# Nine 16-bit products in place of one 32-bit matmul for the edge weight in the first sweep of a graph network

**Profiler page.** One profiled execution on the slowest core, in us unless ns is written; L12 is line 12 of the kernel. 1 busy time (PEld: TensorE's weight loads), 2 busy tenths in 40 slices (PEclk: granted clock), 3 DMA queues, 4 the chain that ended last, 5 costly groups with the idle time before them and its releaser, 6 DMA issues. The chain is left out here.

```text
span 5749.0 us, 84179 instructions
## 1 busy us (share of the span) xinstructions
PE 3139.9 (55%) x16319; PEld 2337.8 (41%) x16319; DVE 2301.4 (40%) x4133; ACT 1225.1 (21%) x2253; POOL 3639.8 (63%) x3810
## 2 busy tenths in 40 slices
PE   1248888888668887245454542333333443333335
PEld 0235555555456666244444442333333333333333
DVE  3324444444556665245555554222222222222224
ACT  0012222222234443123222221111111111111111
POOL 2267777776611014777777774777777767777776
PEclk9578988888889998677777775555555655555556
DMA  9869999999379996334343433455554444455453
GB/s 241 291 194 295 297 298 291 289 296 284 103 238 315 308 315 174 73 102 113 102 113 101 113 107 91 132 131 131 132 131 132 121 117 132 131 132 132 131 132 105
DMA packets 783639, 1015.30 MB, mean 177 GB/s; under 512 B 160497, under 2 KB 492202, under 8 KB 780170
## 3 DMA queue, kind: packets, MB, share of 16 engines
q0 software_dynamic: 134688, 301.60, 21.8%
q10 hardware_dynamic: 306588, 390.09, 20.3%
q1 hardware_dynamic: 342232, 322.26, 18.8%
HBM read 580.89 MB, written 433.03 MB: 176 GB/s over the span
## 5 line engine op out<-in xcount | busy, mean ns | idle before, releaser
L1115 POOL DMA_INDIRECT gath<-sender_table,src_cols x1664 | 1570.0, 944 | 576.5 <-issue 381.2
L1284 DVE TENSOR_TENSOR_SCAN scan<-meta,scan,bank 128x512 f32<-128x512 bf16 x624 | 798.4, 1279 | 1814.7 <-DVEq L1281 1813.1
L1170 PE MATMUL bank<-ident,gath 128*128 128x128 f32 x1664 | 464.1, 434 | 1277.0 <-DMA gath<-sender_table,src_cols 1277.0
L1474 POOL DMA_INDIRECT gath<-attention_table,src_cols x832 | 810.0, 974 | 262.9 <-issue 190.2
L1115 POOL DMA_INDIRECT gath<-joint_table,src_cols x832 | 788.9, 948 | 276.2 <-issue 200.9
L1170 PEld LDWEIGHTS bank<-ident,gath 128*128 128x128 f32 x1664 | 297.7, 217 | 1443.0 <-DMA gath<-sender_table,src_cols 1443.0
L1233 ACT ACTIVATE rows<-bank 128x512 f32<-128x512 f32 x624 | 372.6, 597 | 1993.9 <-ACTq L1231 1916.5
L1195 PE MATMUL bank<-ident,scan 128*128 128x128 f32 x2496 | 579.2, 378 | 4.5 <-PEq L1193 4.5
L1195 PEld LDWEIGHTS bank<-ident,scan 128*128 128x128 f32 x2496 | 479.6, 206 | 142.6 <-issue 142.6
L743 POOL DMA_INDIRECT gath<-scan_rows,end_i x147 | 142.8, 971 | 584.9 <-ACTq L1402 541.0
L1269 DVE TENSOR_SCALAR same<-rank,rank_cols 128x128 f32<-128x128 uint8 x832 | 188.8, 302 | 404.7 <-DVEq L1267 384.3
(11 more groups left out here) (246 smaller groups left out, 4438.4 us busy)
## 6 DMA issues: line engine op xcount, KB each, us to landing
scan_rows<-rows ACTq DMA_DIRECT2D x624, 256.0 KB
recv<-receiver_rows SPq DMA_DIRECT2D x416, 256.0 KB
attention_scan_rows<-rows ACTq DMA_DIRECT2D x208, 264.0 KB
receiver_rows<-gath ACTq DMA_DIRECT2D x26, 2048.0 KB, 11.6
factor_rows<-gath ACTq DMA_DIRECT2D x208, 256.0 KB
gath<-factor_rows SPq DMA_DIRECT2D x208, 256.0 KB
scan_rows<-rows SPq DMA_DIRECT2D x208, 256.0 KB
meta<-edge_meta ACTq DMA_DIRECT2D x416, 128.0 KB
```

Of the source, the lines that this page charges most:

```text
L1115: pool.indirect_dma_start(out=landed[s][:, c, 0:width], out_offset=None, in_=table[:, :], in_offset=bass.IndirectOffsetOnAxis(ap=src_cols[ ...
L1170: ins = pe.transpose(b[:, c * P:(c + 1) * P], g[:, c, 0:F], ident[:, :])
L1284: chain(v.tensor_tensor_scan(scan[s % 2][:, :], go_on, src, scan[1 - s % 2][:, EB - 1:EB], ALU.add if expands else ALU.mult, ALU.max if ex ...
L1474: pool.indirect_dma_start(out=gath[s][:, c, :], out_offset=None, in_=att_d[:, :], in_offset=bass.IndirectOffsetOnAxis(ap=src_cols[:, t:t + ...
```

**Timings so far.**

| | before |
|---|---|
| time, median of 3 (lowest to highest) | 5750.02 us (5741.09 to 5753.91) |
| the profiled execution, time / span | 5750.84 us / 5749.0 us |
| busy in the span: PE, PEld, DVE, ACT, POOL | 3139.9, 2337.8, 2301.4, 1225.1, 3639.8 us |
| mean granted TensorE clock of the span | 0.707 of full speed |
| the weight matmul (L1175), first to last start | 386.0 to 1455.4 us |
| DMA engines, 500 to 1400 us | 263.53 MB, mean 293 GB/s |

**Task.**

```python
# layer 0: h (6250, 128), w (106250,), W1 (257, 128), W2 (128, 128)
msg_in = jnp.concatenate([h[src], h[dst], w[:, None]], axis=1)
msg = jax.nn.relu(msg_in @ W1 + b1) @ W2 + b2
agg = jax.ops.segment_max(msg, dst, num_segments=n)
...
return jax.nn.relu(jnp.concatenate([h, agg], axis=1) @ U1 + c1) @ U2 + c2
# x = layernorm(x + layer(x, ...)) after each of the four layers
# layers 1 to 3: relation messages, attention with 4 heads, mean aggregation twice
```

**Change tried.** The preparation loads the edge weights into SBUF as 128 x 832 f32 (the end zeroed) and splits them into three bf16 parts by rounding, subtracting and rounding again; the row of W1 is split likewise. Each of the three weight parts is written to three rows of a 9 x EP bf16 table in HBM. The three parts of the W1 row go to HBM and come back three times, to make a 9 x 128 tile in which row 3i+j holds part j, beside part i of the edge weights. In the sweep the load of a block's weights is 9 x 512 bf16 (9 KB) in place of 1 x 512 f32 (2 KB), into tiles of its own, and one bf16 matmul with 9 rows of contraction takes the place of the f32 one with one row. The rest of the sweep is as it was.

```diff
--- before.py
+++ after.py
@@ -103,7 +103,7 @@
         meta_d = dram("edge_meta", [3, EP], BF16)
         rank_d = dram("edge_rank", [1, EP], U8)
 
-        weight_d = dram("edge_weight_padded", [1, EP])
+        weight_d = dram("edge_weight_parts", [9, EP], BF16); w1w_d = dram("weight_row_parts", [3, F], BF16)
         dst_d = dram("dst_rows", [T, P])
         last_dst_d = dram("tile_last_dst", [1, T])
         last_first_d = dram("tile_last_first", [1, T], BF16)
@@ -134,7 +134,7 @@
         inv_deg = sb("inv_deg", [P, NT])
         eps = sb("eps", [P, 1])
 
-        w1 = sb("w1", [P, 2, F]); w1w = sb("w1w", [1, F]); b1 = sb("b1", [P, 1])
+        w1 = sb("w1", [P, 2, F]); w1w = sb("w1w", [1, F]); w1w_parts = sb("w1w_parts", [1, 3, F], BF16); w1w_nine = sb("w1w_nine", [9, F], BF16); b1 = sb("b1", [P, 1])
         w2 = sb("w2", [P, F]); b2 = sb("b2", [P, F])
         u1 = sb("u1", [P, 2, F]); c1 = sb("c1", [P, 1]); u2 = sb("u2", [P, F]); c2 = sb("c2", [P, F])
         wm = sb("wm", [P, 2, F]); bm = sb("bm", [P, 1]); wc = sb("wc", [P, 2, F]); bc = sb("bc", [P, 1])
@@ -166,7 +166,7 @@
         small = sb("small", [P, 16, P])
         em, weight_em, sum_em, factor_c = ([small[:, 4 * b + i, :] for b in range(2)] for i in range(4))
         max_in, below_c, drop_c, weight_c, sum_in, left_c, sum_c, hold_c = (small[:, 8 + i, :] for i in range(8))
-        wrow = [small[0:1, 4 * s:4 * s + 4, :].rearrange("p a b -> p (a b)") for s in range(SLOTS)]
+        wrow = [sb(f"wrow{s}", [9, EB], BF16) for s in range(SLOTS)]
         max_c = sb("max_c", [P, P + 1])
         score_o = [sb(f"score_o{s}", [P, CT, HEADS]) for s in range(2)]; first_scores = sb("first_scores", [P, TC, HEADS])
         score_in = [sb(f"score_in{b}", [P, STRETCH, CT * HEADS]) for b in range(2)]; low_c = sb("low_c", [P, P]); send_c = sb("send_c", [P, P])
@@ -266,6 +266,8 @@
             goes, bar, first_b = (carve("x", [TC, P], BF16) for _ in range(3))
             rank_b = carve("x", [TC, P], U8)
             begins = carve("x", [TC, P])
+            weights_f = psb("weights_f", [P, EP // P])
+            weight_parts = carve("x", [3, EP // P], BF16)
             dst_f, src_f, rank_f = carve("gath", [TC, P]), carve("gath", [TC, P]), carve("gath", [TC, P])
             zeros = carve("gath", [EP * F // P // (2 * NG)])
             lasts, junk = carve("gath", [T]), (carve("gath", [T]), small[:, :, :].rearrange("p a b -> p (a b)")[:, 0:T])
@@ -299,6 +301,8 @@
             wm_in = psem("wm_in"); fac_in = [psem(f"fac_in{s}") for s in range(SLOTS)]
             fac_last = same[0]; fac_last_ready = psem("fac_last_ready")
             fac_turned = psem("fac_turned"); fac_tab = psem("fac_tab")
+            weights_loaded = psem("prep_weights_loaded"); parts_ready = psem("prep_parts_ready"); row_parts_ready = psem("prep_row_parts_ready")
+            row_parts_out = psem("prep_row_parts_out"); row_parts_in = psem("prep_row_parts_in")
             facT = psem("facT"); fac_bank_free = psem("fac_bank_free")
             fac_stored = [psem(f"fac_stored{s}") for s in range(2)]
 
@@ -321,6 +325,11 @@
                             first = (c * P + lo - 1) * P
                             sp.dma_start(prev_r[lo:lo + n, c:c + 1],
                                          a["dst"][first:first + n * P].rearrange("(p k) -> p k", k=P)[:, P - 1:P]).then_inc(loaded, 16)
+                    per = EP // P
+                    sp.wait_ge(parts_ready, 1)
+                    sp.sem_inc(parts_ready, -1)
+                    sp.dma_start(weights_f[0:E // per, :], a["edge_weight"][0:E // per * per].rearrange("(p k) -> p k", k=per)).then_inc(weights_loaded, 16)
+                    sp.dma_start(weights_f[E // per:E // per + 1, 0:E % per], a["edge_weight"][E - E % per:E].rearrange("(p k) -> p k", p=1)).then_inc(weights_loaded, 16)
                     sp.dma_start(wm[:, :, :], a["L1_gnn_Wm"].rearrange("(t p) n -> p t n", p=P)).then_inc(wm_in, 16)
                     for t, src in ((w1[:, 0, :], a["L0_gnn_W1"][0:F, :]), (w1[:, 1, :], a["L0_gnn_W1"][F:2 * F, :]),
                                    (w1w[:, :], a["L0_gnn_W1"][2 * F:2 * F + 1, :]),
@@ -361,8 +370,18 @@
                         sp.dma_start(rank_d[0, at].rearrange("(p k) -> p k", k=P), rank_b[0:n, c, :]).then_inc(written, 16)
                         with nc.allow_non_contiguous_dma("one word of each tile"):
                             sp.dma_start(last_first_d[0, c * P:c * P + n].rearrange("(p o) -> p o", o=1), first_b[0:n, c, P - 1:P]).then_inc(written, 16)
-                    sp.dma_start(weight_d[0:1, E:EP], zeros[0:1, 0:EP - E]).then_inc(written, 16)
-                    sp.dma_start(weight_d[0, 0:E].rearrange("(p k) -> p k", k=1250), a["edge_weight"].rearrange("(p k) -> p k", k=1250)).then_inc(written, 16)
+                    sp.wait_ge(parts_ready, 1)
+                    sp.sem_inc(parts_ready, -1)
+                    for i in range(3):
+                        for j in range(3):
+                            sp.dma_start(weight_d[3 * i + j, :].rearrange("(p k) -> p k", p=P), weight_parts[:, i, :]).then_inc(written, 16)
+                    sp.wait_ge(row_parts_ready, 1)
+                    sp.sem_inc(row_parts_ready, -1)
+                    sp.dma_start(w1w_d[:, :].rearrange("(o j) f -> o j f", o=1), w1w_parts[:, :, :]).then_inc(row_parts_out, 16)
+                    sp.wait_ge(row_parts_out, 16)
+                    sp.sem_inc(row_parts_out, -16)
+                    for i in range(3):
+                        sp.dma_start(w1w_nine[3 * i:3 * i + 3, :], w1w_d[:, :]).then_inc(row_parts_in, 16)
 
                     sp.wait_ge(start_out, 1)
                     sp.sem_inc(start_out, -1)
@@ -371,9 +390,11 @@
                     sp.wait_ge(start_written, 32)
                     sp.sem_inc(start_written, -32)
                     sp.dma_start(end_t[:, :], start_d[0, 1:NP + 1].rearrange("(t p) -> t p", p=P)).then_inc(end_in, 16)
-                    sp.wait_ge(written, 16 * (5 * TC + 2))
-                    sp.sem_inc(written, -(16 * (5 * TC + 2)))
-
+                    sp.wait_ge(written, 16 * (5 * TC + 9))
+                    sp.sem_inc(written, -(16 * (5 * TC + 9)))
+
+                    sp.wait_ge(row_parts_in, 48)
+                    sp.sem_inc(row_parts_in, -48)
                     sp.wait_ge(scores_ready, 1)
                     sp.sem_inc(scores_ready, -1)
                     sp.wait_ge(weights_in, 16 * 18)
@@ -485,6 +506,8 @@
 
                     chain(v.memset(zeros[:, :], 0.0))
                     v.sem_inc(zero_ready, 1)
+                    chain(v.memset(weights_f[:, :], 0.0))
+                    v.sem_inc(parts_ready, 1)
                     chain(v.memset(fac_last[:, :, :], 0.0))
                     v.sem_inc(fac_last_ready, 1)
                     chain(v.memset(x_nm[:, N // P:NT, :], 0.0))
@@ -529,6 +552,13 @@
                         v.sem_inc(turned, -1)
                         v.tensor_copy(src_cols[:, c * P:c * P + n], bank[c % 2][:, 0:n])
                         v.tensor_copy(rank_cols[:, c * P:c * P + n], bank[c % 2][:, P:P + n]).then_inc(turn_free, 1)
+                    v.wait_ge(weights_loaded, 32)
+                    v.sem_inc(weights_loaded, -32)
+                    for i in range(3):
+                        chain(v.tensor_copy(weight_parts[:, i, :], weights_f[:, :]))
+                        if i < 2:
+                            chain(v.tensor_tensor(weights_f[:, :], weights_f[:, :], weight_parts[:, i, :], ALU.subtract))
+                    v.sem_inc(parts_ready, 1)
                     v.wait_ge(ident_done, 2)
                     ones_at = over_head[:, :].rearrange("p (t h d) -> p t h d", h=HEADS, d=HID)[:, :, :, 0]
                     chain(v.reduce_sum(tile_of[:, :], ones_at, mybir.AxisListType.X))
@@ -538,6 +568,11 @@
                     v.sem_inc(turned, -1)
                     chain(v.tensor_copy(head_ofT[:, :], bank[4][0:HEADS, 0:P]))
                     v.wait_ge(weights_in, 16 * 18)
+                    for i in range(3):
+                        chain(v.tensor_copy(w1w_parts[:, i, :], w1w[:, :]))
+                        if i < 2:
+                            chain(v.tensor_tensor(w1w[:, :], w1w[:, :], w1w_parts[:, i, :], ALU.subtract))
+                    v.sem_inc(row_parts_ready, 1)
                     for m, w in enumerate((al, ar)):
                         by_head = w[:, :].rearrange("p (h d) -> p h d", h=HEADS)
                         chain(v.tensor_tensor(by_head, by_head, wh[:, :, :], ALU.mult))
@@ -1172,7 +1207,7 @@
                         return
                     for c in range(CT):
                         pe.matmul(b[:, c * P:(c + 1) * P], g[:, c, 0:F], ident[:, :], start=c == 0, stop=False, is_transpose=True)
-                    pe.matmul(b[:, :], w1w[:, :], wrow[r][:, :], start=False, stop=False)
+                    pe.matmul(b[:, :], w1w_nine[:, :], wrow[r][:, :], start=False, stop=False)
                     for c in range(CT):
```

**Effect.** The edit hardly moved the run time (+0.16%).

The changed kernel took 5760.43 us (median of 41 runs, 5748.97 to 5775.87) against 5751.79 us before (median of 42 runs, 5733.7 to 5774.03). The ratio is 1.0016, 95% interval 1.0010 to 1.0021: slower, by some 9 us. The profiled execution after took 5754.19 us, span 5751.9 us, mean granted clock 0.700.

A forecast was written before the change was run, and what follows sets the result against it. It took GpSimd's 1023 us of gathers and issue as untouched in the first sweep, with DMA engines nearly full; 5750 - 20 (sweep) + 5 (preparation) = 5735 us, range 5703 to 5760 us.

The forecast's parts named there:

- the cost of the preparation: Before the first sweep: 1.5 MB more written, about 5 us at 296 GB/s if the DMA engines set its end.
- the splitting on VectorE: In the preparation: some 5 us as an estimate, falling into VectorE's waits of 6.5 and 21.7 us.
- The later sweeps unchanged: Sweeps after the first: no change in their time was added to the 5735 us sum.
- The gain of the sweep: First sweep: 20 us won because TensorE frees a block earlier, the DMA engines holding back about half.
- 33.6 us at the ring's free buffer: GpSimd's wait in the first sweep, read as more of the gathers' issue cost and so untouched.
- 1023 us in all: GpSimd in the first sweep: 788.9 + 200.9 + 33.6 us of work that the change does not touch.
- the 38.3 us at the landing of the factor store: GpSimd's wait in the first sweep, the only part that can be won, about half held back.
- the product's own saving: TensorE, first sweep: about 0.82 us a block, 170 us in all, of the f32 product's 248.4 us.
- the nearest row: Profile row of the nearest 16-bit matmul of 512 columns, 373 ns, used to size the new product.
- The strongest case against: DMA engines alone set a block's pace: nothing won, both 1.5 MB loads paid, about 5765 us; slower given 0.15.
- a lower clock for a less busy TensorE: Part of the slower case: a lightly used TensorE may be granted a lower clock than 0.89.

**Why the prediction was wrong.**

The prediction was 5735 us with a range to 5760 us, faster by 15 us; the kernel came out at 5760.43 us, slower by 0.16% (0.10 to 0.21).

**The main cause of the outcome** is one load that the change adds to the preparation: 127 rows of 3,328 bytes of edge weights into SBUF in one transfer. It was moved one packet at a time (3,328 bytes in some 145 ns where nothing else moved), the packets starting over 36.4 us, and SyncE's queue stood behind it (18.72 us in one issue), so that the first receiver rows left at 74.57 instead of 48.96 us; the first gather of the sweep started 22.0 us later. With nothing changed but this load cut into 112 and 15 rows, the changed kernel took 5719.45 us, ratio 0.9968 (0.9956 to 0.9979) to the kernel before, where with the 127 rows it was 1.0016 (1.0010 to 1.0021). The difference of the ratios, 0.48% or about 27 us (20 to 35 us, as an estimate from the two intervals), is what this one transfer cost; the change without that cost gains 18 us. A second pair gave less, within wide intervals: in the kernel before, with only the loads added and nobody using them, the same cut brought the ratio from 1.0050 to 1.0021, about 17 us. By which steps the delay passes from SyncE's queue to the first gather is not shown throughout.

The Trainium skill, "DMA: Bandwidth & Descriptors", section "Why a DMA increments its semaphore by 16 and not by 1", says that a transfer from SyncE or ScalarE is spread over the largest number of engines up to 16 that divides the slowest dimension of both its sides, and gives 127 partitions as a case that runs on a single engine. The trace agrees: 23 GB/s, one packet at a time, where nothing else moved. By the same rule 112 rows use 16 engines and 15 rows 15; the traces do not name the engines, but the packets of the two started within 2.8 us.

**The step that failed is the cost of the preparation, "about 5 us".** It was worked out from bytes (1.5 MB more to write at 296 GB/s), and the two loads of the edge weights were not priced at all, though the diff showed `weights_f[0:E // per, :]`, which is 127 rows. The loads alone, 0.4 MB that nobody used, added to the kernel before, cost 0.50% (0.35 to 0.66), about 29 us. The bytes cost little: in the kernel with the load cut in two, all writes of the change are made, and what it won, 18 us, is about what the first sweep gained (28.8 us) less what the second lost (some 9 us). What counted was the shape of the one load, and to a lesser part its place ahead of the receiver rows in SyncE's queue: with the loads and the splitting moved behind the receiver rows the ratio was 1.0005 (0.9996 to 1.0015), 0.11% less than in the changed kernel and at the edge of the noise. The prediction let the splitting on VectorE fall into waits; with VectorE's wait and splitting alone moved late the ratio stayed at 1.0015 (1.0005 to 1.0025), so no cost of it shows, within some 6 us.

**"The later sweeps unchanged" was wrong too.** The second sweep took 588.0 us against 578.2 us, at 300 GB/s against 305 GB/s, with its code unchanged. It took 586.5 to 588.0 us in all six kernels with the loads added and 576.8 to 579.3 us in all four without. A kernel that only clears the tile and loads nothing has 578.4 us, one that only shifts the tables behind the weights in HBM has 576.8 us. So the loads, with their semaphore, are its condition; the way they act is open, and it was not tried whether one of them alone, or fewer bytes, does it.

**The gain of the sweep was close in size, but its working was wrong.** The prediction took GpSimd's gathers, their issue time and its 33.6 us at the ring's free buffer as fixed, 1023 us in all, and let only half of the 38.3 us at the landing of the factor store be won, for 20 us. It came out the other way round. The wait at the landing grew to 53.9 us, the wait for the buffer shrank to 12.3 us, and the issue time fell from 200.9 to 190.2 us. The other kernels agree: the landing cost 53.9 to 58.2 us in the five without the f32 product and 32.8 to 41.0 us in the five with it, the buffer 8.1 to 12.3 against 25.4 to 33.6 us. So the late buffer was TensorE's lateness and no issue cost. Between first and last gather 16.5 us were won, and with the product taken out altogether it was the same (1042.7 us against 1042.1): a still cheaper product would win nothing more there. Left out was the end of the sweep. TensorE, the busiest engine there, had fallen 22.8 us behind the last gather and now ended 10.5 us behind: another 12.3 us. The size of the product's own saving was nearly right: the matmul took 419 ns where the nearest row had given 373 ns, and TensorE saved 161 us of the 170 that were counted.

**The strongest case against** the forecast named DMA engines that alone set the pace, and 5765 us. The time came out near, by luck: the sweep did gain, and the loss lay elsewhere. Its further point, a lower clock for a less busy TensorE, shows in the rows (granted 0.85 against 0.89 of 2.4 GHz in 800 to 1000 us, 0.700 against 0.707 over the span), and no cost of it does: the kernel without the product had 0.699 over the span and was the fastest of all.

The sum as the two profiles give it: +22.0 us to the first gather, -28.8 us in the first sweep, +9.6 us until the end of the second, +0.1 us behind it, +2.9 us in all; the medians of some 40 runs each lie 8.6 us apart. Forecast were +5, -20 and 0 us. That the time missed the range by 0.4 us alone is chance as well, since errors of 17 and 9.6 us one way and 8.8 us the other stand behind it.

**What to carry to other kernels.**

Price each transfer that a change adds by its shape and its place in its queue, not by its bytes: a row count like 127 can put all of it on one engine, and what is issued behind it in the same queue stands (18.72 us here). Cut such a load so that the large part has a multiple of 16 rows. A wait is not fixed because it looks like issue cost: see whether the engine that is to become faster is what frees the buffer. When an engine is made lighter, look also at how far it runs behind at the end of the loop, not only at the pace within it.

**What the runs showed of the hardware.**

- One transfer of 127 rows of 3,328 bytes had its packets start over 36.4 us beside heavy filling traffic; those of the same bytes as 112 and 15 rows started within 2.8 us.
- A bf16 matmul of 9 x 512 took 419 ns on average (384 ns at the least), while the f32 one of 1 x 512 took two instructions of 587 ns at the least.
- While that transfer ran, the next small load (2.3 KB) from the same queue took 18.72 us to issue; behind the two cut loads it took 0.26 us.
- A sweep that moves 300 to 305 GB/s took some 9 us more (586.5 to 588.0 against 576.8 to 579.3 us) in every kernel in which two or three small loads had been added some 1,500 us earlier. It is not explained.
